# The addition that ends each tile of the last stage, done by an accumulating DMA

**Profile.** How to read it: one execution, slowest core, us unless ns; L and a number is a source line. 1 busy time by engine, 2 the same in 40 slices (tenths; PEclk the granted TensorE clock), 3 DMA queues, 4 the chain that set the end, 5 groups by cost and what they waited for, 6 DMA issues and landing times. The chain is left out here.

```text
span 14781.7 us, 234897 instructions
## 1 busy us (share of the span) xinstructions
PE 10611.1 (72%) x53340; PEld 3983.8 (27%) x53340; DVE 14068.9 (95%) x12935; ACT 13556.3 (92%) x15112; POOL 11115.4 (75%) x4680
## 2 busy tenths in 40 slices
PE   8995566666666666666666666666666666999998
PEld 5664111111111111111111111111111112444454
DVE  6774999999999999999999999999999998999998
ACT  3444899999999999999999999999999998999997
POOL 2333999999999999999999999999999980000000
PEclk9996999999999999999999999999999999999999
DMA  1116787888888888888887888888788874111111
GB/s 58 45 45 222 257 276 272 276 272 275 274 270 272 272 274 275 273 275 279 272 275 273 278 270 272 270 275 275 270 275 272 276 268 140 46 54 47 54 49 42
DMA packets 1058791, 3220.76 MB, mean 218 GB/s; under 512 B 116248, under 2 KB 342304, under 8 KB 1055654
## 3 DMA queue, kind: packets, MB, share of 16 engines
q1 hardware_dynamic: 987180, 2784.16, 56.9%
q0 software_dynamic: 70784, 426.00, 7.8%
HBM read 3045.97 MB, written 163.79 MB: 217 GB/s over the span
## 5 line engine op out<-in xcount | busy, mean ns | idle before, releaser
L1051 ACT ACTIVATE t_achain<-t_achain 128x976 f32<-128x976 f32 x12240 | 10736.2, 1254 | 169.0 <-PE t_achain L999 168.9
L1084 DVE SCALAR_TENSOR_TENSOR t_vchain<-t_row,cut,t_vchain 128x992 f32<-128x992 f32 x9144 | 10680.0, 1250 | 103.5 <-PE t_vchain L999 58.5
L999 PE MATMUL t_achain<-t_ax,t_awt 64*128 64x464 bf16 (+1 forms) x24576 | 4778.0, 379 | 3576.3 <-ACT t_achain L1051 3133.7
L967 POOL TENSOR_TENSOR t_grun<-t_grun,t_grow 128x1600 f32<-128x1600 f32 x2040 | 7268.4, 3563 | 6.8
L999 PE MATMUL t_vchain<-t_vx,t_vwt 64*128 64x512 bf16 (+1 forms) x18432 | 3623.5, 375 | 113.3 <-DVE t_vchain L1084 79.4
L999 PEld LDWEIGHTS t_achain<-t_ax,t_awt 64*128 64x128 bf16 x24576 | 1178.7, 93 | 7872.7 <-ACT t_achain L1051 7703.6
L970 POOL TENSOR_SCALAR t_grun<-t_grun,wt 128x1600 f32<-128x1600 f32 x2040 | 3239.2, 1588 | 0.1
L999 PEld LDWEIGHTS t_vchain<-t_vx,t_vwt 64*128 64x128 bf16 x18432 | 909.1, 93 | 1059.3 <-DVE t_vchain L1084 1009.1
L1271 PE MATMUL f_chain<-f_t,f_diag 128*128 128x512 f32 x1536 | 803.1, 649 | 219.1 <-ACT f_chain L1386 186.0
L1373 ACT ACTIVATE f_piece<-f_t,f_rel,coef 128x1024 f32<-128x1024 f32 x768 | 919.2, 1229 | 0.2 <-DVE f_ccv L1488 0.2
L345 POOL TENSOR_TENSOR g_sqa<-g_sq 128x512 f32<-128x512 f32 x32 | 40.6, 1268 | 670.1 <-ACT g_sq L475 670.1
(11 more groups left out here) (129 smaller groups left out, 6713.9 us busy)
## 6 DMA issues: line engine op xcount, KB each, us to landing
t_row<-dx_scratch SPq DMA_DIRECT2D x4608, 496.0 KB, 5.7
t_grow<-dx_scratch POOLq DMA_DIRECT2D x256, 1600.0 KB, 10.8
f_t<-t_scratch SPq DMA_DIRECT2D x128, 512.0 KB, 3.6
t_scratch<-t_vout SPq DMA_DIRECT2D x74, 496.0 KB, 5.1
t_vx<-dxs_scratch SPq DMA_DIRECT2D x591, 48.0 KB
t_vx<-dxs_scratch SPq DMA_DIRECT2D x591, 45.0 KB
dxs_scratch<-n_part SPq DMA_DIRECT2D x96, 256.0 KB, 3.8
t_scratch<-t_aout SPq DMA_DIRECT2D x50, 488.0 KB, 4.6
```

What stands on the lines that cost most here:

```text
L967: pool.tensor_tensor(grun[:, f], old, src, ALU.add).then_inc(g_moved, 1)
L999: mm = pe.matmul(chain[:, lo:hi], weights[p0:p0 + HALF], x[p0:p0 + HALF, 0:hi - lo], start=first, stop=True, skip_group_check=True)
L1051: act.activation(achain[g][:, 0:AW], achain[g][:, 0:AW], ACT.Relu).then_inc(a_relued, 1)
L1084: ins = dve.scalar_tensor_tensor(chain, row[:, r], cut, chain, ALU.max, ALU.max)
```

**Timings so far.**

| what | us |
|---|---|
| time, median of 3 runs (14786.18 to 14797.0) | 14793.03 |
| time of the profiled execution | 14784.11 |
| its span | 14781.7 |
| DVE busy in 13000 to 13500 us | 491.16 |
| ACT busy in 13000 to 13500 us | 464.75 |
| PE busy in 13000 to 13500 us | 458.16 |
| POOL busy in 13000 to 13500 us | 0.00 |

**Computes.**

```python
t = jnp.max(xx[:, None, :] + Wt[None, :, :], axis=-1) + bt
z = t[:, :, None]
cvx = jnp.max(z * sl_cvx[None] + of_cvx[None], axis=-1)
ccv = jnp.min(z * sl_ccv[None] + of_ccv[None], axis=-1)
trop = s * cvx + (1.0 - s) * ccv
...
classical = jax.nn.gelu(xf @ Wc + bc, approximate=False)
g = jax.nn.sigmoid(xf @ Wg + bg)
fused = g * trop + (1.0 - g) * classical
out = fused @ Wd + bd
```

**Patch.** VectorE's `end_add` is taken out. For each tile GpSimd waits until VectorE has done that tile's multiplication (`end_mul`, which stands among the merges of the next tile), and then issues a DMA that adds the product in `cvx` onto `cl`, from SBUF to SBUF. Four semaphores count the landings, by block parity and tile parity. TensorE's output products wait on them where they waited on VectorE's count, and VectorE's first operation of a tile waits until the accumulation that read the same `cvx` buffer two tiles earlier has landed.

```diff
-    ORDER = ("x_pair", "end_sum", "c_pair", "end_sub", "c_pair2", "end_mul", "c_merge2", "end_add",
+    ORDER = ("x_pair", "end_sum", "c_pair", "end_sub", "c_pair2", "end_mul", "c_merge2",
              "x_6", "c_4", "x_chain", "c_5", "x_7", "c_6", "c_7")
-    ENDS = 4
+    ENDS = 3
...
+        added = [[sem(f"f_added{par}{k}") for k in range(2)] for par in range(2)]
+        ADDS = FT // 2 * 16
...
+                def step(i, h, par):
+                    for f in range(FT):
+                        if f < FT - 1:
+                            pool.wait_ge(alu_done, done(i, f + 1, "end_mul"))
+                        elif is_last(i):
+                            pool.wait_ge(alu_done, NI * FT * DV + ENDS)
+                        else:
+                            pool.wait_ge(alu_done, done(i + 1, 0, "end_mul"))
+                        pool.dma_start(cl[:, par, f], cvx[:, f % 2], accum_op=ALU.add).then_inc(added[par][f % 2], 16)
+
+                for i in range(NI):
+                    step(i, i // 2, i % 2)
...
-                        pe.wait_ge(alu_done, after)
+                        for k in range(2):
+                            pe.wait_ge(added[par][k], before * ADDS)
...
-                            down(i - 1, 1 - par, f - 1, done(i, 0, "end_add"))
+                            down(i - 1, 1 - par, f - 1, h + par)
...
-                    else:
-                        dve.tensor_tensor(g, g, x, ALU.add).then_inc(alu_done, 1)
...
-                        if not very_first:
-                            dve.wait_ge(alu_done, (i * FT + f) * DV - 2)
+                        if f >= 2:
+                            dve.wait_ge(added[par][f % 2], h * ADDS + f // 2 * 16)
+                        elif not is0(i):
+                            dve.wait_ge(added[1 - par][f % 2], (h + par) * ADDS)
                         dve.scalar_tensor_tensor(x, ti, slope(0, X0), take(0), ALU.mult, ALU.add)\
                             .then_inc(alu_done, 1)
...
-                        end_before(3)
                         dve.tensor_tensor(x, x, take(3), ALU.max).then_inc(alu_done, 1)
```

More of the change, by code:

```diff
@@ L1274, in link, with down @@
                     mm.then_inc(chained, 1)
-                def down(i, par, part, after):
+                def down(i, par, part, before):
                     if part == 0:
-                        pe.wait_ge(alu_done, after)
+                        for k in range(2):
+                            pe.wait_ge(added[par][k], before * ADDS)
                     for j in range(part * DOWN, (part + 1) * DOWN):
@@ L1323, in _ @@
                 for part in range(DOWN_SLOTS):
-                    down(NI - 1, 1, part, NI * FT * DV + ENDS)
+                    down(NI - 1, 1, part, NI // 2)
             @block.scalar
@@ L1435, in end @@
                         dve.tensor_tensor(x, x, g, ALU.subtract).then_inc(alu_done, 1)
-                    elif k == 2:
+                    else:
                         dve.tensor_tensor(x, x, gate[:, f % GR], ALU.mult).then_inc(alu_done, 1)
-                    else:
-                        dve.tensor_tensor(g, g, x, ALU.add).then_inc(alu_done, 1)
                 def step(i, h, par):
```

**After the run.** New time over old: 0.9956, so close to no change.

The changed kernel takes 14723.32 us (14722.19 to 14728.3, 5 runs), the one before 14789.76 us beside it (14781.39 to 14797.0, 5 runs): 66.4 us less, a ratio of 0.9956 with a 95% interval of 0.9943 to 0.9969. 145 us were taken off VectorE, and 106 us were the cap that ScalarE was thought to set.

The account below looks back on a forecast made before the run. VectorE was taken to bound the last stage, with ScalarE and TensorE sharing the pace afterwards. Of 145 us freed, a cap near 106 us less a few us at the end left about 100: 14693 us, 8 in 10 for 14650 to 14800.

Parts of the forecast that it names:

- VectorE sets the pace: Last stage: VectorE is busy 491 of 500 us; dropping one 1.13 us operation per tile frees 145 us over 128 tiles.
- ScalarE follows closely: Last stage: ScalarE waits for VectorE 80.7 + 25.3 = 106 us, which disappears and caps the gain, some 0.85 us a tile.
- ScalarE's 54.2 us of waiting for TensorE's chain products: Last stage: this wait of ScalarE stays at 54.2 us after the change, since TensorE is nearly full too.
- The landing of the last transfer: End of the kernel: the last accumulation must land before the last output products, a few us in place of 1.2.
- The transfer fits: Each tile: the 512 KB transfer takes about 5 to 8 us, within 9.9 us before its buffer is needed; fits narrowly.
- The way to a slower kernel: Each tile's first VectorE operation waits for a 12.5 us landing: 1.4 us more a tile, 180 us, 14973 us; slower 0.21.

**Why the prediction was right in its direction and too large in its gain.**

The kernel before took 14789.76 us and the changed one 14723.32 us. The prediction was 14693 us, a gain of about 100 us, with a range of 14650 to 14800; 66.4 us came. That the time fell within the range is in part luck: the only danger that the prediction prices is a slow transfer, and what took the missing gain was TensorE's clock, which it does not mention.

The main cause of the measured outcome: the addition was on VectorE's path and its removal is worth about 127 us, but half of that is given back because TensorE starts two tiles of every block at half its clock, and ScalarE no longer has the lead over VectorE that hid it. With TensorE kept busy between the real products by products whose results nobody uses (idle products, below), the changed kernel took 14637.15 us and the kernel before 14764.6 us, a difference of 127.5 us. Without idle products, on the same chip, leaving the addition out altogether (no DMA either) brought 63.7 us.

Point by point:

- **VectorE sets the pace, and the addition costs it 1.13 us a tile, 145 us in all.** Right. In most tiles with output products the time from one tile to the next fell from 18.4 to 17.28 us, 1.1 us. With the clock held by idle products, 127 of the 145 us reached the end.
- **ScalarE follows closely, so that its 106 us of waiting for VectorE cap the gain.** Right for this change: that waiting went from 106.0 to 1.8 us, and ScalarE's whole idle time from 160.2 to 96.1 us, 64.1 us less against 66.4 in the kernel's time. But 106 us is a cap only as long as the next term stays: with idle products in both kernels that waiting was 156.4 us before the change, and the gain 127.5 us.
- **ScalarE's 54.2 us of waiting for TensorE's chain products "stays", since TensorE is nearly full too.** This is the step that failed, and it is a term that was mis-sized: it became 94.3 us. It was read as a fixed price of a full TensorE. In fact it is the price of a TensorE that is not full everywhere: at the end of tiles 7 and 0, which have no output products, it stands 4.5 us, its granted clock is 0.50 (1.2 of 2.4 GHz) when it starts again, and the chain product that ScalarE waits for takes 3.78 us in place of 1.88. In the kernel before, that product started 2.7 us ahead of VectorE's next tile, and ScalarE lost its lead there without harm; in the changed kernel it starts 1.1 us ahead, and the delay reaches VectorE. Tiles 0 and 1, which begin with that product, got slower, from 35.7 to 37.8 us together, and the other six got 6.2 us faster. With the idle products the wait fell to 21.1 us, which shows that it was not fixed; in the kernel before the same idle products only exchanged one wait of ScalarE for another (158.0 us in all, in place of 160.2).
- **The landing of the last transfer costs a few us at the end.** Right: from VectorE's first operation of the last tile to the end it is 64.7 us (14661.5 to 14726.2) in place of 61.3 (14720.4 to 14781.7), and 59.7 with neither addition nor DMA.
- **The transfer fits: 5 to 8 us against 9.9 us of room.** Right that it fits, with more margin than thought: 4.4 us from issue to landing in the median, below the estimate, 5.9 at most, and in a tile that was followed through the trace it has landed 5.2 us before its buffer is needed. **The way to a slower kernel, 12.5 us from multiplication to landing, so that VectorE stands at each tile,** did not happen, and taking the transfers out altogether gave the same ratio to the kernel before, 0.9955 against 0.9956.

The average that misled is the busy share: TensorE's 458 of 500 us looked like an engine that is evenly full. By tile it is not: in one block of the kernel before, TensorE is busy 13.30 of 17.81 us in tile 0 and 14.16 of 19.76 us in tile 7, and at least 17.70 us in each of the other six (17.81 to 18.42 us long).

On the clock, the Trainium skill, in "TensorE: Matmul & The Clock Gate", section "Part 1: The HAM clock gate", says that "the default state is throttled, and activity releases the throttle", and its section "HAM oscillation — how this bites in real kernels" tells of a kernel whose every tile starts slow after a wait. The trace agrees: 0.50 in the product behind the stand, 1.00 in the later one.

On the transfer, the Trainium skill, in "DMA: Bandwidth & Descriptors", section "Anatomy of one DMA — SWDGE (gpsimd) path", gives 2.0 us plus the bytes over 436e3 per us, an estimate of 3.2 us for 512 KB. The accumulating transfer of these runs took 4.4 us to landing; no run here times a plain transfer of that size from GpSimd.

**What to carry to other kernels.**

When the engine that sets the pace gets faster, look at what the next engine's waits are made of before they are taken as fixed: a wait that is now absorbed by a lead of an us or two becomes a cost as soon as the lead is used up. Look for stretches of a loop in which TensorE runs dry, tile by tile and not by its share, and read the granted clock of the first product behind each; a few idle products can be worth as much as the change itself (78 us here: on one chip 141.3 us were gained with the idle products, and 63.7 without them and without the DMA). An even spread of the real products over all tiles might do the same; no run here shows it. An elementwise addition onto a tile in SBUF that nobody needs for some us can go to an accumulating DMA, where the 4.4 us to its landing fit.

**What the runs showed of the hardware that was not expected.**

- An accumulating DMA of 512 KB from SBUF to SBUF in float32 landed in 4.4 us (median of 128, 5.9 at most), and GpSimd was busy 0.86 us with each issue. A load of the same size from HBM issued by SyncE took 3.6 us in the same stage.
- It slowed no engine visibly: VectorE's additions and maxima kept 1218 ns (1218 and 1219 before and after for the multiplication), ScalarE's pieces 1229 and 1231 ns, while the stage's DMA share went from 0.16 to 0.31 in the window of 13000 to 13500 us.
- Ten more products at the end of tiles 7 and 0, whose results nobody uses, made the tiles behind them shorter: in the mean of blocks 2 to 14 tile 0 went from 18.7 to 16.7 us and tile 1 from 19.1 to 16.7 us.
